# Attention probabilities in a one-core decoder layer: scaling by the reciprocal row sum inside the fp32r rounding and inside the low part

### What does this kernel compute?

```python
def _L0_attn_ref(x, w_qkv, w_o):          # x: (16, 128, 256), 16 heads of 128
    qkv = jnp.einsum('bsh,hf->bsf', x, w_qkv).reshape(b, s, 3, N_HEADS, D_HEAD)
    q, k, v = ...                          # each (b, heads, s, 128)
    scores = jnp.einsum('bhqd,bhkd->bhqk', q, k) / jnp.sqrt(jnp.float32(D_HEAD))
    probs = jax.nn.softmax(scores, axis=-1)
    values = jnp.einsum('bhqk,bhkd->bhkd', probs, v)   # column sums of probs times v
    return jnp.einsum('bsf,fh->bsh', values.transpose(0, 2, 1, 3).reshape(b, s, -1), w_o)
x = x + _L0_attn_ref(_layernorm(x), ...)
x = x + _L0_xattn_ref(ctx, ctx, _layernorm(x), ssm_kernel, D, 8)   # long convolution, gating
x = x + _L0_ffn_ref(_layernorm(x), weight, bias)
```

### Which lines change?

The division of the whole 128x512 block on VectorE goes. ScalarE's rounding reads the undivided exponentials and multiplies by the reciprocal row sum, which is one number a partition and sequence: so four instructions of 128x128 in place of one of 128x512. The low part is formed by one instruction a sequence too, (exponential times reciprocal) minus high part. ScalarE now waits for the reciprocal, not for the division.

```diff
             def probs_high(g, h):
-                act.wait_ge(divided, g * HEADS + h + 1)
+                act.wait_ge(inv_ready, g * HEADS + h + 1)
                 after(act, col_done, g * HEADS + h - 1)
-                nc.scalar.activation(probs_hi[:, h % 2], probs[:, :, :], ACT.Copy).then_inc(probs_hi_ready, 1)
+                for b in range(NB):
+                    last = nc.scalar.activation(probs_hi[:, h % 2, b], probs[:, b], ACT.Copy,
+                                                scale=row_inv[:, h % 2, b:b + 1])
+                last.then_inc(probs_hi_ready, 1)
...
-            def divide(g, h):
-                dve.wait_ge(inv_ready, g * HEADS + h + 1)
-                inv = row_inv[:, h % 2].rearrange("p (b k) -> p b k", k=1).to_broadcast([P, NB, SEQ])
-                nc.vector.tensor_tensor(probs[:, :, :], probs[:, :, :], inv, ALU.mult).then_inc(divided, 1)
-
             def probs_low(g, h):
                 dve.wait_ge(probs_hi_ready, g * HEADS + h + 1)
-                nc.vector.tensor_tensor(probs_lo[:, h % 2], probs[:, :, :], probs_hi[:, h % 2].bitcast(F32),
-                                        ALU.subtract).then_inc(probs_lo_ready, 1)
+                for b in range(NB):
+                    last = nc.vector.scalar_tensor_tensor(probs_lo[:, h % 2, b], probs[:, b], row_inv[:, h % 2, b:b + 1],
+                                                          probs_hi[:, h % 2, b].bitcast(F32), ALU.mult, ALU.subtract)
+                last.then_inc(probs_lo_ready, 1)
...
                     if runs(kind, t - 2):
                         row_inverse(g, t - 2)
-                        divide(g, t - 2)
```

More of the change, by code:

```diff
@@ L202, in decoder_layer @@
         inv_ready, col_done = sem("inv_ready"), sem("col_done")
-        divided, probs_hi_ready, probs_lo_ready = sem("divided"), sem("probs_hi_ready"), sem("probs_lo_ready")
+        probs_hi_ready, probs_lo_ready = sem("probs_hi_ready"), sem("probs_lo_ready")
         v_done, v_saved = sem("v_done"), sem("v_saved")
@@ L762, in finish @@
                     row_inverse(g, h)
-                    divide(g, h)
                     probs_low(g, h)
```

### What does the profiler show before the change?

The page is one execution under the profiler, slowest core; times in us unless marked ns, Lnnn a source line. Parts: engine busy times, 40 slices in busy tenths (PEclk is TensorE's granted clock), DMA queues, the critical chain, the costliest instruction groups (busy, mean ns, idle before and its releaser), DMA issues.

```text
span 620.2 us, 10103 instructions
## 1 busy us (share of the span) xinstructions
PE 558.5 (90%) x3272; PEld 490.6 (79%) x3272; DVE 432.9 (70%) x789; ACT 318.8 (51%) x954; POOL 328.6 (53%) x420
## 2 busy tenths in 40 slices
PE   3999999999969799999987799999996889998294
PEld 2788889998858688898877689898886778887194
DVE  5476564665788876666789985666689986645974
ACT  3567665565555456456544465655644356554100
POOL 4433675534475487453466685653456864802841
PEclk9999999999998999999998999999997989999677
DMA  8485321012102010032102100140111100100000
GB/s 261 148 231 186 103 69 34 1 53 69 43 26 60 26 35 20 17 119 61 38 19 67 34 17 18 33 118 21 33 35 34 32 20 18 53 34 1 0 1 34
DMA packets 50501, 34.47 MB, mean 56 GB/s; under 512 B 2816, under 2 KB 50336, under 8 KB 50336
## 3 DMA queue, kind: packets, MB, share of 16 engines
q1 hardware_dynamic: 50464, 34.00, 18.3%
HBM read 31.87 MB, written 4.22 MB: 58 GB/s over the span
## 4 chain that ended last, share of the span: by engine, by line
PE 59%; DVE 28%; ACT 7%; issue 4%; POOL 1%; DMA 0%; DVEq 0%; ACTq 0%
PE bank_s L856 7%; DVE kv_mem L231 5%; PE bank_o L809 4%; DVE kv_mem L235 4%; PE bank_o L811 4%; PE bank_o L810 4%; DVE vals_lo L613 3%; PE bank_v L809 3%; PE bank_v L810 3%; PE bank_q L809 3%; PE bank_v L811 3%; PE bank_q L811 3%; PE bank_q L810 3%; PE bank_k L811 3%; PE bank_k L809 3%
## 5 line engine op out<-in xcount | busy, mean ns | idle before, releaser
L457 ACT ACTIVATE probs<-bank_s,neg_max 128x128 f32<-128x128 f32 x256 | 90.6, 367 | 131.8 <-DVE neg_max L585 131.8
L339 POOL TENSOR_TENSOR w_hi<-w_raw,zero 128x512 fp32r<-128x512 f32 x64 | 73.5, 1148 | 97.2 <-PE bank_k L811 97.2
L809 PE MATMUL bank_o<-wo_hi,vals_hi 128*128 128x256 f32 x256 | 76.8, 300 | 25.1 <-DVE vals_lo L613 25.1
L342 POOL TENSOR_TENSOR w_lo<-w_raw,w_hi 128x512 fp32r<-128x512 f32 x64 | 94.9, 1483 | 5.0
L601 DVE TENSOR_TENSOR probs_lo<-probs,probs_hi 128x512 fp32r<-128x512 f32 x64 | 60.3, 942 | 40.8 <-ACT probs_hi L465 40.4
L364 POOL TENSOR_TENSOR kv_mem<-ctx_T 128x256 f32<-128x256 f32 (+7 forms) x128 | 61.1, 512 | 52.2 <-PE bank_x L930 28.0
L585 DVE TENSOR_REDUCE neg_max<-bank_s 128x4 f32<-128x512 f32 x64 | 44.0, 688 | 55.3 <-PE bank_s L856 55.1
L613 DVE TENSOR_TENSOR vals_lo<-v_sb,vals_hi 128x512 fp32r<-128x512 f32 x64 | 48.9, 764 | 40.7 <-ACT vals_hi L475 40.7
L809 PEld LDWEIGHTS bank_o<-wo_hi,vals_hi 128*128 128x128 f32 x256 | 50.2, 196 | 31.3 <-DVE vals_lo L613 30.1
L811 PE MATMUL bank_o<-wo_hi,vals_lo 128*128 128x256 f32 x256 | 74.0, 289 | 0.0
L810 PE MATMUL bank_o<-wo_lo,vals_hi 128*128 128x256 f32 x256 | 73.8, 288 | 0.0
(11 more groups left out here) (110 smaller groups left out, 1444.8 us busy)
## 6 DMA issues: line engine op xcount, KB each, us to landing
w_raw<-in_L_attn_w_qkv SPq DMA_DIRECT2D x128, 128.0 KB, 2.3
inputs<-in_x SPq DMA_DIRECT2D x8, 256.0 KB, 3.4
gated<-in_L_attn_w_qkv SPq DMA_DIRECT2D x8, 256.0 KB, 3.6
gated<-in_L_attn_w_o SPq DMA_DIRECT2D x8, 256.0 KB, 4.2
inputs<-in_ctx SPq DMA_DIRECT2D x4, 512.0 KB, 3.6
x<-in_x SPq DMA_DIRECT2D x4, 512.0 KB, 4.5
toeplitz_rows<-padded_kernel SPq DMA_DIRECT2D x1, 2048.0 KB, 12.7
toeplitz<-toeplitz_rows SPq DMA_DIRECT2D x1, 2048.0 KB, 8.0
```

Of the source, the lines that this page charges most:

```text
L339: nc.gpsimd.tensor_tensor(hi, raw, zero[:, :].to_broadcast([P, 2 * KC * HD]), ALU.add).then_inc(w_hi_ready, 1)
L342: nc.gpsimd.tensor_tensor(lo, raw, hi.bitcast(F32), ALU.subtract).then_inc(w_ready, 1)
L457: last = nc.scalar.activation(probs[:, b], bank_s[:, b * SEQ:(b + 1) * SEQ], ACT.Exp, bias=neg_max[:, h % 2, b:b + 1], accum_out=row_sum[: ...
L809: nc.tensor.matmul(out_, a_hi, b_hi, start=start, stop=False)
```

### How long did it take before?

| what | value |
|---|---|
| time, median of 3 runs | 621.0 us (620.88 to 622.24) |
| the profiled execution's span | 620.2 us |
| PE busy | 558.5 us, 90% |
| DVE (VectorE) busy | 432.9 us, 70% |
| ACT (ScalarE) busy | 318.8 us, 51% |
| POOL (GpSimd) busy | 328.6 us, 53% |
| division, 128x512, x64 | 50.0 us, mean 781 ns |
| rounding of the probabilities, 128x512, x64 | 40.6 us, mean 634 ns |
| their low part, 128x512, x64 | 60.3 us, mean 942 ns |
| PE busy from 160 to 300 us | 131.66 of 140 us |

### What was predicted before the run?

TensorE was taken to bound most of the span. Elsewhere, 0.72 us off the chain, less 0.35 and 0.25 us added, left 0.15 to 0.2 us a step; some 16 steps gave 3 us, so 618.0 us, range 614.0 to 623.0.

### Faster or slower?

New time over old: 1.0715, so slower.

The changed kernel takes 666.68 us (median of 4 runs, 663.07 to 667.43) against 621.49 us before: a ratio of 1.0715, 95% interval 1.0691 to 1.0739. It is 45 us slower, far outside the forecast range of 614 to 623 us. The profiled execution has a span of 664.9 us.

The account below looks back on a forecast made before the run.

Parts of the forecast that it names:

- three more VectorE instructions: In VectorE's low part, cut from one instruction into four: overlapping, they add 0.25 us to the chain in a step.
- four ScalarE instructions in place of one: In ScalarE's rounding: with some overlap they add 0.35 us to the chain, with bounds of 0.2 and 0.6.
- the chain: From VectorE's reciprocal over division and ScalarE's rounding to the low part: 2.1 us, to become 0.15 to 0.2 us shorter.
- the removed division: On VectorE, between reciprocal and rounding: its removal takes 0.72 us, a little more in the mean, off the chain.
- the change can give nothing where TensorE is busy: For most of the span TensorE bounds the kernel, busy 131.66 of 140 us from 160 to 300 us: no gain there.
- some 16 steps: Five or six heads in each of the three later groups, where VectorE is behind; the shorter chain gains 3 us.
- The way to a slower kernel that the prediction named: Small VectorE instructions stretched beside GpSimd, low part 1.8 us, rounding 0.5 us more, chain 0.6 us longer: about 631 us; chance 0.23.

### Why was the prediction wrong?

The prediction was 618.0 us, slightly faster; the kernel took 666.7 us. The main cause of the 45 us is the low part of the probabilities, cut from one VectorE instruction a head into four. With it put back as one instruction alone, the kernel took 619.9 us; with the low part of the kernel before cut in four and nothing else changed, that kernel rose from 622.4 to 658.0 us. The small instructions are held up beside GpSimd's: 97 of the 256 took over 410 ns, where half took 350 or less, and all 97 overlap a GpSimd instruction. With GpSimd's splitting of the weights cut to one column in both kernels, the gap between them shrank from 45 to 11.2 us.

Point by point:

- The prediction let three more VectorE instructions add 0.25 us a head to the low part. This is the step that failed. The low part went from 0.94 to 2.10 us a head, 1.16 us more. The starts themselves were sized about right: four plain subtractions that nothing holds up took 0.88 us in place of 0.68, so 0.20 us. Two terms were put at nothing in the sum: the reciprocal as a number for each partition, read four times (0.24 us), and the time for which the instructions are held up, which grew by 0.71 us a head. The mean of 942 ns against 690 ns for the very instruction to be cut, in the profile before, said that it is disturbed in most heads: in 46 of 64 it took over 700 ns, and all 46 overlap a GpSimd instruction.
- The Trainium skill, page "SBUF — State Buffer", section "Who interferes with whom", says that a VectorE instruction with two SBUF inputs contends with a GpSimd instruction that reads SBUF, and that whichever comes second is fully blocked until the first is done. The trace agrees: an instruction of the changed kernel that started 0.02 us behind a GpSimd instruction of 1.27 us took 1.40 us instead of 0.35 and ended 0.15 us behind it.
- The prediction let four ScalarE instructions in place of one add 0.35 us, with bounds of 0.2 and 0.6. Measured: 0.634 to 1.278 us, 0.64 us more, just outside. 0.09 us is the number for each partition (one instruction of 128x512 with it took 0.725 us). The Trainium skill, page "ScalarE: Activation LUTs", section "What ACT_TABLE_LOAD costs", gives 186 ns and 0.833 ns an element for an ACTIVATE, 93 ns more for each such operand, and an overlap of 93 ns between neighbours. By an estimate from it, four of 128 with one such operand need 1.26 us; the trace has 1.28.
- The prediction took 0.72 us or a little more off the chain for the removed division. The mean time from the end of the reciprocal to the start of the rounding fell from 0.89 to 0.43 us, by 0.46 us. In 27 of 64 heads the rounding starts 0.04 us behind the reciprocal and the whole gain is there; in the other 37 ScalarE came to it later, in 26 of them as it still copied q.
- Together: the way from the start of the reciprocal to the end of the low part was 2.70 us in the mean before (the prediction read 2.1 from one head that nothing disturbed) and grew to 4.02 us, by 1.3 us, where the prediction had it 0.15 to 0.2 us shorter.
- The prediction held that the change can give nothing where TensorE is busy, and counted only some 16 steps. That overlooks the other direction: a chain that fits beside TensorE's work can outgrow it. VectorE's wait for the scores, ahead of the row maximum, was 55.1 us in all before the change and 25.7 us after. Read as the chain's slack, that is 0.86 us a head before, less than the growth of 1.3 us; this reading is argued, not tested. What is measured: TensorE's waits for the low part rose from 1.1 to 30.7 us, in 33 heads; from 27 to 150 us, where it had been busy 121.53 of 123 us, it was busy 114.51; and the delay grew by 12 to 13 us in each of the first three groups of 16 heads and by 7 us in the fourth. The loss is 45/64 = 0.7 us a head in the mean over 64 heads, not 16. The forecast of no gain there wasn't quite right either: with neither instruction cut and the first sequence's reciprocal for all four, the removed division gave 9.6 us, and that kernel was busy 122.36 of the same 123 us with 741 matmuls for 736.
- The way to a slower kernel that the prediction named, small instructions stretched beside GpSimd and a slower rounding, is the one that happened. It had 1.8 us for the low part (2.10 measured) and a chain 0.6 us longer (1.3 measured), and counted 16 steps of it, 631 us, with a chance of 0.23 for any slower kernel.

What stays open: the 11.2 us between the two kernels that are left when GpSimd's weight splitting is cut. TensorE's waits for the low part are 5.0 us of it; the rounding in four, which cost 7.1 us beside a low part in one piece, is another candidate. Nor was TensorE's clock tested by itself. By an estimate, the 10.2 us more of TensorE's busy time that fell at half the clock cost about 5 us; with the low part in one piece the mean granted clock was 0.957 to 0.967, as before the change (0.957 to 0.963), for 0.95 to 0.957 in the changed kernel, so this part too went away with the cut into four.

### What carries over to other kernels?

Before one instruction is cut into several, compare its mean duration with its shortest: where the mean is already well above it, something holds it up, and each piece can be held up anew. Price a change to a chain between engines in every step, including those where another engine is at its limit, by asking how much slack the chain has there; a growth beyond the slack costs in all of them. A pass over a whole tile may be cheaper than its removal, when the removal cuts its neighbours: with neither rounding nor low part cut, removing the division gave 9.6 us (612.8 us, a kernel that uses one sequence's reciprocal for all four), and the two cuts that the right reciprocals need cost 54 us (612.8 to 666.7).

### What did the runs show of the hardware that had not been expected?

- VectorE and GpSimd can alternate instruction by instruction: in one head the four small instructions took 0.35, 1.40, 0.70 and 0.64 us, the last three each until 0.15 us behind the end of one GpSimd instruction. Such a row of short VectorE instructions goes at GpSimd's pace; over the kernel, 97 of 256 took over 410 ns.
- Who pays shifts with the cut. GpSimd's w_lo instruction (the low part of the split weights) had a median of 1.61 us before and 1.27 us after; it took over 1.3 us in 40 of 64 heads before, 38 of them beside a long two-operand VectorE instruction, and in 4 heads after. GpSimd's busy time fell from 328.6 to 298.0 us while the kernel got slower.
- A number for each partition as scalar costs VectorE some 60 ns an instruction (681 to 741 ns at 128x512, 275 to 337 ns at 128x128, shortest durations), and ScalarE 90 ns (634 to 725 ns at 128x512, means).
